# Small operations moved from VectorE to GpSimd and ScalarE, and the sort masks, second step and last splits reordered, in a token-tower kernel

**Trace summary.** How to read it: one execution, slowest core, us unless ns; L and a number is a source line. 1 busy time by engine, 2 the same in 40 slices (tenths; PEclk the granted TensorE clock), 3 DMA queues, 4 the chain that set the end, 5 groups by cost and what they waited for, 6 DMA issues and landing times.

```text
span 83.9 us, 2130 instructions
## 1 busy us (share of the span) xinstructions
PE 73.0 (87%) x711; PEld 61.3 (73%) x711; DVE 51.4 (61%) x181; ACT 35.3 (42%) x101; POOL 47.4 (57%) x76
## 2 busy tenths in 40 slices
PE   4999997588899569699999999999999999999800
PEld 1394373254694328599999998999999999999700
DVE  1388969889999995942834777787899920000000
ACT  3985373113342741652565666666504120202110
POOL 7606482430088882877787878774000878778720
PEclk9999999999999999999999999999999999999999
DMA  1777899999400000011107000012110325363744
GB/s 34 147 263 264 328 426 441 423 414 399 169 8 0 0 0 1 32 46 54 42 6 195 1 4 8 0 32 63 32 37 10 125 70 185 129 218 73 279 144 169
DMA packets 5586, 11.05 MB, mean 132 GB/s; under 512 B 1448, under 2 KB 3692, under 8 KB 5192
## 3 DMA queue, kind: packets, MB, share of 16 engines
q1 hardware_dynamic: 3770, 8.39, 27.4%
q0 software_dynamic: 1008, 1.14, 5.6%
q10 hardware_dynamic: 798, 1.38, 4.4%
HBM read 8.07 MB, written 2.84 MB: 130 GB/s over the span
## 4 chain that ended last, share of the span: by engine, by line
PE 48%; DVE 20%; POOL 14%; issue 8%; ACT 2%; DMA 2%; POOLq 2%; DVEq 0%
PE ps L769 15%; POOL attention L478 13%; PE ps L778 12%; PE ps L612 6%; PE ps L743 5%; PE ps L647 3%; PE ps L621 3%; DVE stats L875 2%; DVE x L883 2%; DMA table_rows<-acc 2%; POOLq L102 1%; DVE wide_rows L930 1%; PE ps L635 1%; ACT act_hid L570 1%; DVE mv L878 1%
## 5 line engine op out<-in xcount | busy, mean ns | idle before, releaser
L478 POOL DMA_INDIRECT attention<-table_rows,tok_place x12 | 11.9, 991 | 10.7 <-DMA table_rows<-acc 7.4
L570 ACT ACTIVATE act_hid<-ps,w_now 128x128 f32<-128x128 f32 x44 | 12.6, 369 | 7.8 <-PE ps L769 7.8
L470 POOL DMA_INDIRECT tok_place<-row_places,tok x12 | 12.7, 1062 | 3.7 <-issue 3.7
L778 PE MATMUL ps<-w_sb,act_hid 128*128 (+1 forms) x104 | 13.8, 275 | 0.0
L769 PE MATMUL ps<-xT,w_now 128*128 x88 | 12.0, 279 | 0.9 <-ACT xT L563 0.7
L778 PEld LDWEIGHTS ps<-w_sb,act_hid 128*128 128x128 f32 x104 | 12.7, 192 | 0.0
L612 PE MATMUL ps<-zeros 128*128 128x512 bf16 x31 | 11.1, 468 | 1.2 <-DVE zeros L858 1.2
L769 PEld LDWEIGHTS ps<-xT,w_now 128*128 128x128 f32 x88 | 10.7, 192 | 1.3 <-issue 1.2
L797 PE MATMUL ps<-acc,pick 128*128 128x128 bf16 x100 | 9.9, 220 | 0.0
L797 PE MATMUL ps<-tab_rest,pick 128*128 128x128 bf16 x100 | 9.7, 218 | 0.0
L797 PE MATMUL ps<-tab_low,pick 128*128 128x128 bf16 x100 | 9.6, 218 | 0.0
(11 more groups left out here) (162 smaller groups left out, 134.9 us busy)
## 6 DMA issues: line engine op xcount, KB each, us to landing
w_sb<-w SPq DMA_DIRECT2D x1, 2064.0 KB, 12.7
w_sb<-w SPq DMA_DIRECT2D x1, 2048.0 KB, 17.1
mm_in<-x_mm SPq DMA_DIRECT2D x1, 1280.0 KB, 8.1
out<-attention ACTq DMA_DIRECT2D x5, 256.0 KB
b_sb<-b SPq DMA_DIRECT2D x1, 512.0 KB, 17.9
out<-attention SPq DMA_DIRECT2D x2, 256.0 KB
acc<-rows_by_expert SPq DMA_DIRECT2D x1, 390.0 KB, 3.3
table_rows<-acc SPq DMA_DIRECT2D x5, 64.0 KB
```

The costliest lines, as they stand in the source:

```text
L470: pool.indirect_dma_start(out=tok_place[:, j:j + 1], out_offset=None, in_=row_places.ap()[:, :], in_offset=bass.IndirectOffsetOnAxis(ap=to ...
L478: pool.indirect_dma_start(out=got[:, j, :], out_offset=None, in_=table_rows.ap()[:, :], in_offset=bass.IndirectOffsetOnAxis(ap=tok_place[: ...
L570: act.activation(act_hid[:, b % 2, c, :], ps_hid[b % 2][:, c, :], ACT.Gelu, bias=w1_step[b][:, F + c:F + c + 1]).then_inc(gelu_done, 1)
L778: mm = pe.matmul(ps_y[b % 2], act_hid[:, b % 2, c, :], w2_sb[:, one(b, experts[b]), c, :], start=(c == 0), stop=(c == FC - 1))
```

**Timings so far.**

| | before |
|---|---|
| median of 3 executions | 86.87 us |
| the three executions | 86.06, 86.87, 96.22 us |
| the profiled execution, own time | 85.66 us |
| its span | 83.9 us |
| busy: PE, PEld, DVE, ACT, POOL | 73.0, 61.3, 51.4, 35.3, 47.4 us |
| chain that ended last, by engine | PE 48%, DVE 20%, POOL 14%, issue 8%, ACT 2% |

**Reference program.**

```python
h = tok_ref(x, ...)            # embedding, sines, velocity rows with a layer norm
xn = layernorm(h)
q, k, v = split_heads(xn @ W_qkv + b_qkv)
att = softmax((q - k) * SCALE, axis=-1) * v
h = h + xn + att @ W_proj + b_proj
xn = layernorm(h)
probs = softmax(xn @ Ws + bs)
route, prob_max = argmax(probs), max(probs)
y = gelu(xn @ W1[route] + b1[route]) @ W2[route] + b2[route]
out = (h + y * prob_max)
```

**Change tried.** It takes the bias and weight differences, the bias splits, two of the three head multiplications and three tiles' splits of the finished table from VectorE to GpSimd, fuses and moves the velocity rows and the third pair's statistics ahead of the first shift, puts all six early sort masks ahead of the step count, has ScalarE stage the second step's weights, starts the third sort ahead of the second step, and orders the weighing and the last splits anew. Some matmuls on zeros (`keep_warm`) are left out as well.

```diff
-    WEIGHED = {5: (0, 2), 6: (2, 5), 7: (5, 8)}
-    WEIGHED.update((b, (b, b + 1)) for b in range(8, STEPS - 1))
+    WEIGHED = {5: (0, 2), 6: (2, 4), 7: (4, 6), 8: (6, 8), 9: (8, 10), 10: (10, 11), 11: (11, 12)}
+    POOL_TILES = 3
...
+            pool.wait_ge(ties_set, 2)
+            pool.wait_ge(rw_in, 16)
+            row = rw[:, D:]
+            pool.tensor_tensor(rw[:, D:2 * D], rw[:, 0:D], rw[:, D:2 * D], ALU.subtract).then_inc(bias_row, 1)
+            pool.wait_ge(bias_row, 1)
+            pool.tensor_tensor(rest[:, :], row, bias_high, ALU.subtract).then_inc(bias_rest, 1)
+            pool.wait_ge(bias_rest, 1)
+            pool.tensor_tensor(bias3[2 * QUARTER:, :], rest[2 * QUARTER:, :], bias_mid[2 * QUARTER:, :],
+                               ALU.subtract).then_inc(bias_low, 1)
+            pool.wait_ge(bias_low, 1)
+            pool.wait_ge(w_in, 16)
+            pool.tensor_tensor(w[:, D:2 * D], w[:, 0:D], w[:, D:2 * D], ALU.subtract).then_inc(wz_done, 1)
+            pool.wait_ge(wz_done, 1)
...
+            pool.wait_ge(scale_in, 16)
+            pool.wait_ge(h_added, 1)
+            t, n = NOTES_AND_VEL, HALF
+            pool.tensor_tensor(h_beta[0:n, :], h[0:n, t, :], vel_gb[0:n, 1, :], ALU.add).then_inc(beta_added, 1)
             pool.wait_ge(x1_done, 2)
             residual(0, PAIR_ORDER[0])
+            pair_root(PAIR_ORDER[2], mv, rstd)
+            pool.wait_ge(x1_done, 3)
             residual(1, PAIR_ORDER[1])
-            pair_root(PAIR_ORDER[2], mv, rstd)
             residual(2, PAIR_ORDER[2])
+
+            def share(i, g):
+
+                a = slice(2 * g, 2 * g + 2)
+                pool.wait_ge(pv_done, i + 1)
+                pool.wait_ge(zrec_done, i + 1)
+                pool.tensor_tensor(att[:, a, :].rearrange("p t (h d) -> p t h d", d=DH),
+                                   pv[:, a, :].rearrange("p t (h d) -> p t h d", d=DH),
+                                   zrec[:, a, :, :].broadcast_to([P, 2, H, DH]), ALU.mult).then_inc(att_done, 1)
+
+            share(0, PAIR_ORDER[0])
+            share(1, PAIR_ORDER[1])
...
+            for t in range(POOL_TILES):
+                pool.wait_ge(tab_done, t + 1)
+                pool.tensor_tensor(tab_rest[:, t, :], acc_rows[:, t, :], acc_high[:, t, :], ALU.subtract
+                                   ).then_inc(pool_rest_done, 1)
+                pool.wait_ge(pool_rest_done, t + 1)
+                pool.tensor_tensor(tab_low[:, t, :], tab_rest[:, t, :], tab_mid[:, t, :], ALU.subtract
+                                   ).then_inc(pool_low_done, 1)
...
-            x1T_copy(0, PAIR_ORDER[0])
-            sines(2)
-            act.activation(scratch[:, 2:3], zeros[0:1, 0:1], ACT.Exp)
+            sines(2)
+            act.activation(scratch[:, 2:3], zeros[0:1, 0:1], ACT.Exp)
...
             xT_copy(0)
+            act.wait_ge(steps_done, 1)
+            e = act.value_load(step_expert[0:1, 1:2], min_val=0, max_val=1)
+            act.wait_ge(w1_in, 16)
+            act.activation(w1_step[1], w1_sb[:, bass.ds(e, 1), :].rearrange("p a n -> p (a n)"), ACT.Copy
+                           ).then_inc(w1_first, 1)
             xT_copy(1)
...
-                keep_warm((1, 4)[i])
+                keep_warm(1)
...
             expert(1)
+            sort(2, 0, 3)
             up(1)
-            sort(2)
+            sort(2, 3)
...
             fraction(0)
             fraction(1)
             dve.wait_ge(sines_done, 1)
             dve.wait_ge(emb_in, 16)
             stat1(0, PAIR_ORDER[0])
+            fraction(2)
             dve.wait_ge(sines_done, 2)
             stat1(1, PAIR_ORDER[1])
             norm1(0, PAIR_ORDER[0])
...
+            scaled = tick(dve.scalar_tensor_tensor(vn[0:n, :], ps_vel[0:n, :], mv[0:n, TILES, 0:1], vel_gb[0:n, 0, :],
+                                                   ALU.subtract, ALU.mult))
             norm1(1, PAIR_ORDER[1])
             root_ready()
-            then(dve.tensor_scalar(vn[0:n, :], ps_vel[0:n, :], mv[0:n, TILES, 0:1], rstd[0:n, TILES, :],
-                                   ALU.subtract, ALU.mult))
-            shift(0, PAIR_ORDER[0])
-            dve.wait_ge(scale_in, 16)
-            then(dve.tensor_tensor(vn[0:n, :], vn[0:n, :], vel_gb[0:n, 0, :], ALU.mult))
-            then(dve.tensor_tensor(vn[0:n, :], vn[0:n, :], vel_gb[0:n, 1, :], ALU.add))
-            t = NOTES_AND_VEL
-            then(dve.tensor_tensor(h[0:n, t, :], h[0:n, t, :], vn[0:n, :], ALU.add))
+            after(scaled)
+            dve.wait_ge(beta_added, 1)
+            then(dve.scalar_tensor_tensor(h[0:n, t, :], vn[0:n, :], rstd[0:n, TILES, :], h_beta[0:n, :],
+                                          ALU.mult, ALU.add))
             stat1(2, PAIR_ORDER[2])
             dve.wait_ge(con_in, 16)
             dve.tensor_scalar(center[:, :], ident, -1 / D, None, ALU.add).then_inc(center_done, 1)
+            shift(0, PAIR_ORDER[0])
...
-            for step, i in ((shift, 1), (norm1, 2), (weigh, 0), (share, 0), (weigh, 1), (shift, 2), (share, 1),
-                            (gate_copy, 0), (weigh, 2), (share, 2),
+            for step, i in ((shift, 1), (norm1, 2), (weigh, 0), (share, 0), (weigh, 1), (share, 1), (gate_copy, 0),
+                            (shift, 2), (weigh, 2), (share, 2),
...
-            sort_picking(SORT_ORDER[0], 0, SORT_EARLY)
+            for t in SORT_ORDER:
+                sort_picking(t, 0, SORT_EARLY)
...
-            sort_picking(SORT_ORDER[1], 0, SORT_EARLY)
...
-            sort_picking(SORT_ORDER[2], 0, SORT_EARLY)
...
-            for t in SORT_ORDER[3:]:
-                sort_picking(t, 0, SORT_EARLY)
...
-            stage(1)
...
-                for k in range(*WEIGHED.get(b, (0, 0))):
-                    if 8 <= b < 6 + TILES:
-                        picking(b - 6, 0, FIRST_TOKENS)
+                for i, k in enumerate(range(*WEIGHED.get(b, (0, 0)))):
                     weigh_step(k)
-                    if 6 <= b <= 7 and k == WEIGHED[b][0]:
-                        picking(b - 6, 0, FIRST_TOKENS)
-                if b >= 8:
-                    rest_and_low(b - 8)
-            rest_and_low(TILES - 2)
+                    if 6 <= b < 6 + PAIRS:
+                        picking(2 * (b - 6) + i, 0, FIRST_TOKENS)
+                if b == 10:
+                    rest_and_low(3)
             t, b = TILES - 1, STEPS - 1
             dve.wait_ge(tab_done, TILES - 1)
-            then(dve.scalar_tensor_tensor(acc[:, t, 0:D], b2_sb[:, E - 1, :], step_weight[:, b, :], acc[:, t, 0:D],
-                                          ALU.mult, ALU.add))
+            dve.scalar_tensor_tensor(acc[:, t, 0:D], b2_sb[:, E - 1, :], step_weight[:, b, :], acc[:, t, 0:D],
+                                     ALU.mult, ALU.add).then_inc(last_bias, 1)
+            rest_and_low(4)
+            dve.wait_ge(last_bias, 1)
             dve.wait_ge(down_done, STEPS)
```

More of the change, by code:

```diff
@@ L128, in build @@
         rest = sb("rest", [BIAS_ROWS, 3 * D + E])
-        part = sb("part", [BIAS_ROWS, 3 * D + E], BF16)
-        second = sb("second", [BIAS_ROWS, 3 * D + E], BF16)
+        bias_high = rw.bitcast(BF16).rearrange("p (n two) -> p n two", two=2)[:, D:, 1]
+        bias_mid = rest.bitcast(BF16).rearrange("p (n two) -> p n two", two=2)[:, :, 1]
         bias3 = sb("bias3", [BIAS_ROWS, 3 * D + E], BF16)
@@ L157, in build @@
         vn = sb("vn", [P, D])
+        h_beta = sb("h_beta", [P, D])
         attention = sb("attention", [P, 6, TILES, D])
@@ L244, in build @@
         w1_staged = sem("w1_staged")
+        w1_first = sem("w1_first")
         zeros_set = sem("zeros_set")
@@ L262, in build @@
         wz_done = sem("wz_done")
+        bias_row = sem("bias_row")
         bias_rest = sem("bias_rest")
-        bias_part = sem("bias_part")
-        bias_second = sem("bias_second")
-        bias_done = sem("bias_done")
+        bias_copied = sem("bias_copied")
+        bias_low = sem("bias_low")
+        h_added = sem("h_added")
+        beta_added = sem("beta_added")
+        last_att_done = sem("last_att_done")
         hx_done = sem("hx_done")
@@ L319, in build @@
         last_ids = sem("last_ids")
+        last_bias = sem("last_bias")
         high_done = sem("high_done")
@@ L323, in build @@
         low_done = sem("low_done")
+        pool_rest_done = sem("pool_rest_done")
+        pool_low_done = sem("pool_low_done")
         last_rest_done = sem("last_rest_done")
@@ L472, in _ @@
                     in_offset=bass.IndirectOffsetOnAxis(ap=tok[:, j:j + 1], axis=0)).then_inc(tok_places, 16)
+            for t in range(POOL_TILES):
[5 more added lines that the diff above has]
+                                   ).then_inc(pool_low_done, 1)
+                pool.wait_ge(pool_low_done, t + 1)
             pool.wait_ge(tok_places, DMA_JOBS * 16)
@@ L504, in _ @@
             sines(0)
-            act.wait_ge(bias_part, 1)
-            act.activation(bias3[0:QUARTER, :], part[0:QUARTER, :], ACT.Copy)
```

(83 more changed lines are left out.)

**Predicted.** One dependent chain: VectorE bounds up to the sort, TensorE through the expert steps, VectorE for the last table rows, then GpSimd's gathers. 0.7 + 0.35 + 0.5 + 0.6 = 2.15 us off about 86.5 gives 84.4 us, range 83.2 to 86.2.

**Outcome.** The kernel now needs 3.5% less time.

The changed kernel took 83.67 us (median of 4 executions, 82.93 to 84.68) against 86.75 us before; the ratio is 0.9647 with a 95% interval of 0.958 to 0.9714, so it is 3.5% faster.

A forecast was written before the change was run, and what follows sets the result against it.

The forecast's parts named there:

- Attention: Up to the last attention rows: work ahead of the first shift, two head multiplications off VectorE; 0.7 us gained.
- Sort: At the sort: step count moves behind the six early masks, third GpSimd split nearly as late; only 0.35 us gained.
- Second step: Ahead of the second expert step: late masks and half the third sort fill TensorE's 0.68 us wait; 0.5 us gained.
- End: At the last table rows: three tiles' splits on GpSimd, so VectorE is ready in time; 0.6 us gained.
- The feared way out: GpSimd's serial start delays first normalisation, head multiplications slower: together about 1.2 us, giving 85.6 us; chance within 2% 0.33.

The follow-up runs named there:

- the front alone: The kernel before with only the edits up to the second statistics (up to the routing); masks, second step, weighing and splits as before: 84.84 us, ratio 0.9845.

**Why the prediction was right, and where its terms were wrong.**

The forecast was 84.4 us with a range of 83.2 to 86.2, and 83.67 was measured. Its four terms were 0.7 us in the attention, 0.35 at the sort, 0.5 at the second step and 0.6 at the end, 2.15 in all; the span fell by 2.8 us.

**The main cause of the measured outcome** is that VectorE reaches the second statistics, the start of the second layer norm, 1.38 us sooner (20.41 us instead of 21.79), half of the whole gain. With the part up to the routing alone in the old kernel, the ratio to before was 0.9845 (0.9763 to 0.9927). Of the 1.38 us, 1.17 are there at the third pair's normalisation. With the first shift put back ahead of the velocity rows, which is the old order with the new operations, that normalisation came at 15.40 us, 0.44 later than in the changed kernel and 0.73 sooner than before. So the order gives 0.44 us. Of the 0.73, 0.57 are one fused operation on the velocity rows where three stood between the first shift and the third pair's statistics, and 0.15 an earlier first shift; these two are read from the rows, and the fusion was not undone alone. The last 0.21 us come behind the normalisation, where two head multiplications have left VectorE.

Putting single moves back inside the new order gives larger prices: 0.98 us for the two multiplications and about 0.5 us at the third normalisation for the bias and weight differences (against executions with the same course of the clock). Such prices tell what the new order needs, not what the old kernel lost: there the multiplications and the bias work stood in better places, and the first normalisation came at 8.35 us instead of 8.29. The matmuls on zeros that the change leaves out were not put back; before, TensorE still waited 0.30 us behind them for the third normalisation, so they held up nothing there.

**Attention, 0.7 predicted, 1.38 measured.** The mechanism was right and the term mis-sized by half. "The third pair should start about 0.8 us sooner": it started 1.17 us sooner. The second shift used to start late on VectorE, at 15.01 us; it now waits 0.82 us for TensorE's scores and begins at 14.16. The scores themselves also started 0.28 us sooner (12.99 us instead of 13.27); part of that is scatter, for kernels with the same front and the same course of the clock started them between 12.82 and 13.17. The prediction then let the gain shrink to 0.7 by the second statistics; it grew by 0.21 instead. The two head multiplications had taken 0.42 us each, but in place of the one behind the third shift VectorE now waits 0.48 us for ScalarE's exponentials.

One thing is left undone there. The third inverse root (the factor by which the third pair is normalised) is ready on GpSimd at 13.54 us, but in VectorE's order the third normalisation stands behind the second shift, which waits for TensorE, and TensorE then waits 1.02 us for the normalisation. A kernel with the two exchanged was not run.

**Sort, 0.35 predicted.** The first up projection came only 0.11 us sooner relative to the second statistics. The part up to the routing alone, with old masks, took 11.07 us there and the whole change 10.67, so masks first gain 0.40 us by that difference; with the second step as before in both, it is 0.41 (11.07 and 10.66). But 0.29 us of it only makes up what the front alone had lost: the last normalisation's two operations take 1.25 us beside GpSimd's splits instead of 0.89. The prediction saw GpSimd only as the last to finish, not as a brake on VectorE.

**Second step, 0.5 predicted, 0.68 measured.** The mechanism was right: with the second step as before, TensorE's 0.68 us wait was back and the fourth up projection 0.67 us later. At the last table rows 0.45 us of it were left: VectorE's last operations, beside which GpSimd works, went faster there (below).

**End, 0.6 predicted, about 0.2 measured.** The step that failed is "With three tiles' splits on GpSimd, idle there, VectorE is ready in time". The last table rows began 1.87 us behind the start of the last down projection before and 1.68 after, a gain of 0.19. VectorE's remaining operations there took 0.43 to 0.52 us instead of 0.29 to 0.35 while GpSimd made its splits. With all splits back on VectorE, the last table rows began at the same time, 39.33 us behind the second statistics instead of 39.37, and 1.65 us behind the last down projection. So the move is worth nothing, and the small gain comes with the rest of the new order of weighing and splits. What GpSimd costs there shows with the second step as before: its splits ended earlier against VectorE's last rows, and these began 1.46 us behind the last down projection, 0.22 sooner than in the changed kernel.

**Not in the prediction.** In the profile of before, the ninth step came 0.34 us late, which no other kernel shows, old code or new. By these profiles that part of 2.8 us is not the change's. The rest behind the last table rows is 0.10 us.

**How near the sum came** is partly luck. The four terms measured 1.38 + 0.11 + 0.68 + 0.19 = 2.36 us, near the 2.15 of the forecast, because 0.68 too little in the attention and 0.18 too little at the second step stand against 0.24 and 0.41 too much at the sort and the end.

**The feared way out** was GpSimd's serial start. Its four operations ended at 6.74 us and its first root still waited 0.25 us for VectorE, so that it cost nothing; and the head multiplications took 0.60 us each on GpSimd against 0.42 on VectorE, off the critical path.

The Trainium skill, SBUF — State Buffer, section "Who interferes with whom", states that a VectorE instruction with two SBUF inputs contends with a GpSimd instruction that reads SBUF, and that one with at most one SBUF input, outside the two-port modes, does not. The rows agree: 0.43 to 0.52 us against 0.29 to 0.35 for two SBUF inputs, and 0.28 us in both cases for the operation with one input in PSUM. The two normalising operations, which read one tile, slowed too (1.25 us against 0.89); whether they run in a two-port mode no run here shows. The Trainium skill, GPSIMD Engine Reference, section "Engine selection", calls GpSimd about twice as slow for operations with two inputs; here it was 0.40 against 0.28 us at 128x128, 1.4 times, and the measurement decides.

**What to carry to other kernels.**

Count what stands between the operation that one engine waits for and the operation that releases it: fusing three small operations into one there gave 0.57 us and moving them to the other side of a shift 0.44, while moving two multiplications to GpSimd and reordering around them gave 0.21. What an operation costs when it is put back into the new order (0.98 us for the same two) is not what its move had gained. Beside VectorE operations that read two tiles from SBUF, work moved to GpSimd can pay nothing: six operations moved, 0.04 us difference, because five that stayed grew by 0.70 us together and part of the six had run in idle time. Before counting a moved operation as gained, look which rows will run at the same time; and compare a profile stage by stage from a common mark, because one execution carries delays (0.34 us at one step, 0.5 to 0.9 us at the third normalisation here) that have nothing to do with the edit.

**What was not expected of the hardware.**

With the same code, TensorE's clock took two courses in the first 15 us. In the profiles of before, after, and the runs with the first shift, the multiplications and the splits put back, six 512-column matmuls on zeros took 2.74 us, four later ones still 1.91 to 1.92, and the pace doubled only at about 12 us, although the granted clock's column reads 1.00 all along. In the other three profiles the four matmuls took 1.03 us at 6 us; TensorE then idled 1.48 to 2.62 us waiting for VectorE, and the granted clock fell to 0.50 (1.2 GHz) until 14 or 15 us. The early rise thus ended worse: the third normalisation came at 15.61 and 15.68 us instead of 14.79 to 15.14 with the same VectorE code ahead of it.

The last copy of a table tile to memory, the same transfer in all kernels, took from 1.39 us (before) to 2.46 us (the second step as before) on the chain, and the gathers start behind it; that is as large as most terms of the prediction.
